# Weights of the feed-forward layer summed and quantised during self attention

**Trace summary.** The page is one execution under the profiler, slowest core; times in us unless marked ns, Lnnn a source line. Parts: engine busy times, 40 slices in busy tenths (PEclk is TensorE's granted clock), DMA queues, the critical chain, the costliest instruction groups (busy, mean ns, idle before and its releaser), DMA issues. The chain is left out here.

```text
span 224.4 us, 4387 instructions; the slowest of 8 cores (222.8 to 224.4 us)
## 1 busy us (share of the span) xinstructions
PE 195.5 (87%) x1426; PEld 148.9 (66%) x1426; DVE 159.0 (71%) x407; ACT 131.8 (59%) x399; POOL 118.7 (53%) x210
## 2 busy tenths in 40 slices
PE   1798999999999999999999898898647899489784
PEld 1576377756777787877788685696335567368672
DVE  1169757997798448779376886577978667839975
ACT  2100335765568766878677889959829485253650
POOL 0337536783669329547627886579937570102100
PEclk9999999999999999999999999999995899959999
DMA  5874951483032393000000480000000000000002
GB/s 124 193 245 140 210 142 38 99 255 84 0 94 67 62 315 103 0 4 0 0 3 0 110 272 1 4 0 0 3 0 0 1 3 0 0 3 0 1 0 93
DMA packets 13062, 14.99 MB, mean 67 GB/s; under 512 B 2672, under 2 KB 9584, under 8 KB 13040
## 3 DMA queue, kind: packets, MB, share of 16 engines
q1 hardware_dynamic: 12848, 14.46, 24.1%
q10 hardware_dynamic: 192, 0.26, 0.3%
HBM read 10.00 MB, written 0.52 MB: 47 GB/s over the span
## 5 line engine op out<-in xcount | busy, mean ns | idle before, releaser
L946 POOL TENSOR_SCALAR x_prob<-x_prob,x_rden 128x256 f32<-128x256 f32 x64 | 30.8, 494 | 19.2 <-DVE x_rden L1134 19.2
L373 POOL TENSOR_TENSOR s_rotated<-s_straight,s_crossed 128x512 f32<-128x512 f32 x16 | 20.4, 1275 | 19.0 <-DVE s_crossed L517 18.9
L381 POOL TENSOR_SCALAR s_prob<-s_prob,s_rden 128x128 f32<-128x128 f32 x32 | 18.4, 576 | 17.7 <-DVE s_rden L552 17.6
L1042 ACT ACTIVATE x_prob<-score,x_nmax 128x256 f32<-128x256 f32 x44 | 20.7, 492 | 8.4 <-DVE x_nmax L1129 8.4
L1270 PE MATMUL turned<-ident,x_prob 128*128 128x128 f32 x128 | 20.9, 289 | 0.7 <-POOL x_prob L946 0.7
L441 ACT ACTIVATE s_prob<-score,s_nmax 128x128 f32<-128x128 f32 x21 | 7.8, 372 | 23.1 <-DVE s_nmax L546 23.1
L1270 PEld LDWEIGHTS turned<-ident,x_prob 128*128 128x128 f32 x128 | 14.3, 144 | 6.3 <-issue 2.7
L546 DVE TENSOR_REDUCE s_nmax<-score 128x1 f32<-128x128 f32 (+1 forms) x42 | 12.9, 348 | 6.9 <-PE score L671 6.8
L633 PE MATMUL out_bank<-s_xt,s_wqk 128*128 128x256 f32 x64 | 16.8, 407 | 0.3 <-DVE s_crossed L517 0.2
L1129 DVE TENSOR_REDUCE x_nmax<-score 128x2 f32<-128x512 f32 x22 | 14.9, 679 | 1.7 <-PE pair L1254 1.7
L633 PE MATMUL pair<-s_xt,s_wqk 128*128 128x256 f32 x64 | 15.3, 381 | 0.6 <-DVE s_crossed L517 0.6
(11 more groups left out here) (220 smaller groups left out, 625.7 us busy)
## 6 DMA issues: line engine op xcount, KB each, us to landing
s_kq<-s_rotated SPq DMA_DIRECT2D x60, 64.0 KB, 2.1
s_wqk<-a_w_qk SPq DMA_DIRECT2D x8, 256.0 KB, 7.7
f_w_in<-f_w SPq DMA_DIRECT2D x2, 1024.0 KB, 8.8
s_wv<-a_w_v SPq DMA_DIRECT2D x2, 512.0 KB, 8.0
x<-x SPq DMA_DIRECT2D x2, 256.0 KB, 6.2
x<-a_w_o SPq DMA_DIRECT2D x1, 512.0 KB, 5.4
s_stage<-a_w_o SPq DMA_DIRECT2D x1, 512.0 KB, 7.1
x_prob<-c_w_k SPq DMA_DIRECT2D x1, 512.0 KB, 4.8
```

Source lines behind the costliest of these rows:

```text
L373: nc.gpsimd.tensor_tensor(rotated[:, g % 2, :, n % 2, :], straight[:, n % 2, :, :], crossed[:, n % 2, :, :], ALU.add).then_inc(rotated_don ...
L381: nc.gpsimd.tensor_scalar(pr[:, 0:P], pr[:, 0:P], rden[:, h % 4, 0:1], 1.0, ALU.mult, ALU.mult)
L946: last = nc.gpsimd.tensor_scalar(pr, pr, rden[:, h % 4, q:q + 1], 1.0, ALU.mult, ALU.mult)
L1042: last = nc.scalar.activation(prob[:, t % 4, at], s_bank(b, t)[:, at], ACT.Exp, bias=nmax[:, t % 4, q:q + 1], accum_out=den[:, t % 4, q:q ...
```

**Old kernel.**

- three runs, us: 242.64, 243.19, 227.7
- the profiled execution, us: 226.43
- its span on the slowest core, us: 224.4
- busy, us: PE / DVE / ACT / POOL: 195.5 / 159.0 / 131.8 / 118.7
- 40 to 125 us: PE / DVE / ACT / POOL: 83.92 / 62.30 / 60.77 / 53.18 of 85
- 140 to 145 us: 3.94 / 2.63 / 5.00 / 2.55 of 5
- 155 to 160 us: 3.32 / 4.79 / 4.03 / 5.00 of 5
- 160 to 165 us: 3.79 / 3.49 / 4.20 / 4.85 of 5
- 165 to 170 us: 1.88 / 4.33 / 1.62 / 1.13 of 5, TensorE's granted clock 0.89
- 170 to 175 us: 4.63 / 3.36 / 3.49 / 4.21 of 5, granted clock 0.50
- DMA, mean: 67 GB/s

**Task.**

```python
def act_quant(x):
    scale = 127.0 / jnp.clip(jnp.max(jnp.abs(x), axis=-1, keepdims=True), 1e-05)
    return jnp.clip(jnp.round(x * scale), -128, 127) / scale

def weight_quant(w):
    scale = 1.0 / jnp.clip(jnp.mean(jnp.abs(w)), 1e-05)
    return jnp.clip(jnp.round(w * scale), -1, 1) / scale
...
x = x + self_attention(_layernorm(x))          # 16 heads of 64, causal, rotary
x = x + cross_attention(_layernorm(x), ctx)    # 16 heads of 16
h = bit_linear(_layernorm(x), w1)              # 256 -> 1024
h = silu(depthwise_conv1d(h))                  # 3 taps along the sequence
x = x + bit_linear(h, w2)                      # 1024 -> 256
```

**Change tried.** The weights are loaded twice. The first copies go to memory of the keys and values of sequence 1 that is not yet written (second half of `kq1`, and `v_tok1`), and only their absolute sums are taken, in place, on ScalarE in steps 7 to 10 of sequence 0. The second copies are loaded to memory of sequence 0 that is no longer read (`kq0`, now kept to the end and called `spare`, and `v_tok0`); they are rounded, bounded and finished there in steps 3 to 15 of sequence 1, and the bf16 results lie in the first half of `spare`. SyncE issues the first loads ahead of the output weights, waits for the sums ahead of the moves of keys (1, 2), and issues the second loads before and after the cross attention's weights. The bounds and finishes are now in halves. Everything of this is removed from cross attention and the feed-forward part.

```diff
+        self.spare = sb("spare", [P, 4096])
+        self.w_abs, self.w_mean, self.w_scale = sb("w_abs", [P, 2, 2]), sb("w_mean", [P, 2]), sb("w_scale", [P, 2])
+        self.ones, self.minus_round, self.plus_round = sb("ones", [P, P]), sb("minus_round", [P, 1]), sb("plus_round", [P, 1])
...
-    kq = [sb(f"kq{b}", [P, H // 2, 2, T]) for b in range(B)]
+    kq = [core.spare[:, :].rearrange("p (a n t) -> p a n t", n=2, t=T), sb("kq1", [P, H // 2, 2, T])[:, :, :, :]]
...
+def forward_weights(nc, core, t, before):
+
+    F = 1024
+    ROUND = 1.5 * 2.0 ** 23
+    PIECES, HALVES = 4, 2
+
+    def sem(name):
+        return core.sem("g_" + name)
+
+    sources = [t["f_w1"].rearrange("(k p) n -> p k n", p=P), t["f_w2"].rearrange("(k p) n -> p k n", p=P)]
+    w_q = [core.spare[:, 1024 * n:1024 * n + 1024].bitcast(bf16).rearrange("p (k n) -> p k n", n=src.shape[2])
+           for n, src in enumerate(sources)]
+
+
+    v_flat = [v[:, :, :].rearrange("p t c -> p (t c)") for v in before.v_tok]
+    summed = [v_flat[1], before.kq[1][:, 4:8, :, :].rearrange("p a n t -> p (a n t)")]
+    rounded = [core.spare[:, 2048:4096], v_flat[0]]
+
+    w_abs, w_mean, w_scale, ones = core.w_abs, core.w_mean, core.w_scale, core.ones
+    minus_round, plus_round = core.minus_round, core.plus_round
+    sum_bank = core.y[:, T:T + 2]
+
+    consts_made = core.consts_made
+    sums_loaded = sem("sums_loaded")
+    weights_loaded = [sem(f"w{n + 1}_loaded") for n in range(2)]
+    w_abs_done = sem("w_abs_done")
+    w_sum_ready = sem("w_sum_ready")
+    w_step = sem("w_step")
+    w_rounded, w_bounded, w_quantised = ([sem(f"w{n + 1}_{done}") for n in range(2)]
+                                         for done in ("rounded", "bounded", "quantised"))
+
+    def half_of(w, half):
+
+        return w[:, F * half:F * half + F]
+
+    def matrix(flat, n):
+
+        return flat.rearrange("p (k n) -> p k n", n=sources[n].shape[2])
+
+    def sync(sp):
+        def load_for_sums():
+
+            for n in (1, 0):
+                sp.dma_start(matrix(summed[n], n), sources[n]).then_inc(sums_loaded, 16)
+
+        def wait_for_sums():
+
+            sp.wait_ge(w_abs_done, 2 * HALVES)
+
+        def load_again(n):
+
+            if n == 0:
+                sp.wait_ge(before.s_ready.sem, before.s_ready.after(0, 16))
+            else:
+                sp.wait_ge(before.pv_done.sem, before.pv_done.after(0, 16))
+            sp.dma_start(matrix(rounded[n], n), sources[n]).then_inc(weights_loaded[n], 16)
+
+        return load_for_sums, wait_for_sums, load_again
+
+    def gpsimd(pool):
+        def constants():
+
+            nc.gpsimd.memset(ones[:, :], 1.0).then_inc(consts_made, 1)
+            nc.gpsimd.memset(minus_round[:, :], -ROUND).then_inc(consts_made, 1)
+            nc.gpsimd.memset(plus_round[:, :], ROUND).then_inc(consts_made, 1)
+
+        def round_weights(n, piece):
+
+            if n == 0 and piece == 0:
+
+                pool.wait_ge(w_step, 2)
+            if piece == 0:
+                pool.wait_ge(weights_loaded[n], 16)
+            w = rounded[n][:, 512 * piece:512 * piece + 512]
+            nc.gpsimd.tensor_scalar(w, w, w_scale[:, n:n + 1], ROUND, ALU.mult, ALU.add).then_inc(w_rounded[n], 1)
+
+        return constants, round_weights
+
+    def scalar(act):
+        def sum_weights(n, half):
+
+            act.wait_ge(sums_loaded, 32)
+            w = half_of(summed[n], half)
+            nc.scalar.activation(w, w, ACT.Abs, accum_out=w_abs[:, half, n:n + 1]).then_inc(w_abs_done, 1)
+
+        def finish_weights(n, half):
+
+            if n == 0 and half == 0:
+                act.wait_ge(consts_made, 4)
+            act.wait_ge(w_bounded[n], half + 1)
+            flat = core.spare[:, 1024 * n:1024 * n + 1024].bitcast(bf16)
+            nc.scalar.activation(half_of(flat, half), half_of(rounded[n], half), ACT.Identity,
+                                 bias=minus_round[:, 0:1]).then_inc(w_quantised[n], 1)
+
+        return sum_weights, finish_weights
+
+    def vector(dve):
+        def mean_of_weights():
+
+            dve.wait_ge(w_sum_ready, 1)
+            nc.vector.tensor_scalar(w_mean[:, :], sum_bank, 1.0 / (D * F), 1e-5, ALU.mult,
+                                    ALU.max).then_inc(w_step, 1)
+            dve.wait_ge(w_step, 1)
+            nc.vector.reciprocal(w_scale[:, :], w_mean[:, :]).then_inc(w_step, 1)
+
+        def bound_weights(n, half):
+
+            w = half_of(rounded[n], half)
+            dve.wait_ge(w_rounded[n], PIECES // HALVES * (half + 1))
+            nc.vector.tensor_scalar(w, w, ROUND + 1.0, ROUND - 1.0, ALU.min, ALU.max).then_inc(w_bounded[n], 1)
+
+        return mean_of_weights, bound_weights
+
+    def tensor(pe):
+        def sum_weights(values):
+
+            pe.wait_ge(consts_made, 3)
+            pe.wait_ge(w_abs_done, 2 * HALVES)
+            pe.wait_ge(before.y_lo_done.sem, before.y_lo_done.after(0, values))
+            for half in range(HALVES):
+                last = nc.tensor.matmul(sum_bank, ones[:, :], w_abs[:, half, :], start=(half == 0),
+                                        stop=(half == HALVES - 1))
+            last.then_inc(w_sum_ready, 1)
+
+        def sums_read():
+
+            pe.wait_ge(w_step, 1)
+
+        return sum_weights, sums_read
...
-            for n in range(2):
-                sp.dma_start(w_in[n][:, :, :], sources[n]).then_inc(weights_loaded[n], 16)
...
+        W_SUM_STEP, W_BOUND_STEPS, W_FINISH_STEPS = 11, [6, 7, 13, 14], [7, 9, 14, 15]
...
             load_constants()
             for g in range(1, GROUPS):
                 moves(0, g)
+            load_for_sums()
             load_weights()
             for g in range(GROUPS):
+                if g == 2:
+                    wait_for_sums()
                 moves(1, g)
+            load_again(0)
             load_cross_weights()
+            load_again(1)
             load_cross()
             load_forward()
...
+                    if b == LAST and 3 <= h < 7:
+                        round_weights(0, h - 3)
+                    if b == LAST and 10 <= h < 14:
+                        round_weights(1, h - 10)
...
-                        round_weights(n // 4, n % 4)
...
+                    if b == 0 and 7 <= h < 11:
+                        sum_weights(1 - (h - 7) // 2, (h - 7) % 2)
+                    if b == LAST and h in W_FINISH_STEPS:
+                        finish_weights(*divmod(W_FINISH_STEPS.index(h), 2))
...
-                    if b == 0 and h == 10:
-                        sum_weights(0, 0)
-                    if b == 0 and h == 11:
-                        sum_weights(0, 1)
-                    if b == 0 and h == 12:
-                        sum_weights(1, 0)
-                    if b == 0 and h == 13:
-                        sum_weights(1, 1)
-                    if b == LAST and h == 7:
-                        finish_weights(0)
...
-            finish_weights(1)
...
+                    if b == 0 and h == W_SUM_STEP:
+                        mean_of_weights()
+                    if b == LAST and h in W_BOUND_STEPS:
+                        bound_weights(*divmod(W_BOUND_STEPS.index(h), 2))
...
-                    if b == LAST and h == 0:
-                        mean_of_weights()
-                    if b == LAST and h == 5:
-                        bound_weights(0)
...
-                    if b == LAST and h == 10:
-                        bound_weights(1)
...
+                    if b == 0 and h == W_SUM_STEP + 1:
+                        sums_read()
                     a_step(b, h, b == 0, True, b < LAST)
+                    if b == 0 and h == W_SUM_STEP:
+                        sum_weights((h - 5) // 2)
...
```

More of the change, by code:

```diff
@@ L126, with __init__ @@
 class SelfAttentionDone:
-    def __init__(self, moves, v_ready, v_done, exp_done, pt_act_done, pt_dve_done, y_lo_done, out_done):
+    def __init__(self, kq, v_tok, s_ready, pv_done, moves, v_ready, v_done, exp_done, pt_act_done, pt_dve_done,
+                 y_lo_done, out_done):
+        self.kq, self.v_tok, self.s_ready, self.pv_done = kq, v_tok, s_ready, pv_done
         self.moves, self.v_ready, self.v_done = moves, v_ready, v_done
@@ L770, in self_attention @@
     return Phase(sync, gpsimd, scalar, vector, tensor, DRAIN), SelfAttentionDone(
-        moves_done, v_ready, v_done, exp_done, pt_act_done, pt_dve_done, y_lo_done, out_done)
+        kq, v_tok, s_ready, pv_done, moves_done, v_ready, v_done, exp_done, pt_act_done, pt_dve_done, y_lo_done, out_done)
 def cross_attention(nc, memory, core, t, before):
@@ L1352, in cross_attention, with __init__ @@
         v_done, k_full_done, exp_done, pt_even_done, pt_odd_done, y_lo_done, out_done)
-def feed_forward(nc, memory, core, t, before, cross, out):
+class ForwardWeights:
+    def __init__(self, w_q, w_mean, quantised, minus_round, plus_round):
+        self.w_q, self.w_mean, self.quantised = w_q, w_mean, quantised
+        self.minus_round, self.plus_round = minus_round, plus_round
```

(52 more changed lines are left out.)

**Outcome.** New time over old: 1.0246, so slower.

The changed kernel is slower by 2.5%: 232.32 and 232.93 us against 227.49 and 227.7 us of the kernel before, ratio 1.0246 with a 95% interval of 1.0189 to 1.0302. (Of each kernel's four executions two more, of 242 to 246 us, had a lower clock on some cores and are left out.) The forecast was 226.5 us, about 1 us faster, with a range of 221 to 231 us: the change came out on the other side, and outside that range.

A forecast was written before the change was run, and what follows sets the result against it. The prediction took TensorE to set the pace through self attention (busy 83.9 of 85 us) and to wait in later cross attention. It summed 227.7 - 5 + 4.5, about 227, and took 226.5 us, range 221 to 231.

The forecast's parts named there:

- The wait, foreseen and mis-sized: Self attention, step 7: ScalarE, ready for the sums at 46.3 us, stands until about 52 us for their loads.
- the landing time: First loads, issued at 41.4 us: the same two megabytes needed up to 10.6 us to land, so about 52 us.
- The price of the wait: Self attention: TensorE loses about 3 us while ScalarE stands, and near 1 us more from the sums in the next steps.
- both terms behind it: TensorE has some 2.5 us of work in hand; the next steps hold 1.3 us of sums each, costing near 1 us.
- its way to the other side: Self attention: ScalarE's wait idles TensorE, its clock falls to 0.50, loss 8 us, time 231 us; slower by over 2%: 0.20.
- The sign for it: TensorE idle for over 3 us at ScalarE's wait, then clock 0.50, as from 170 to 175 us after such a gap.
- The gain: Cross attention: bounds, finishes and absolute sums leave, two TensorE waits of 1.68 and 1.21 us mostly go; about 5 us gained.
- Work for free time: Self attention: roundings, bounds and finishes fit into free time; ScalarE, VectorE and GpSimd have 23 to 32 us free each.
- The second loading: Self attention: it pushes the cross weights back by up to 3 us and may hold ScalarE once, 0.5 us lost.

**Why the prediction was wrong.**

**The cause.** The change is slower because ScalarE, in step 7 of the first sequence, waits for weights that were issued only 5 us before, and everything behind it in self attention waits with it. The wait was 3.8 to 8.5 us by core. With the sums two steps later, and nothing else changed, the ratio to before is 0.996 in place of 1.0246; with the loads 12 us earlier it is 0.996 too. With that load and that wait alone added to the old kernel it took 232.46 us, as long as the whole change; its longest wait, of 8.9 us, cost 6.9 us. In the change itself the stretch from step 5 to step 13 of the first sequence, in which the wait stands, took 8.4 us longer on the slowest core, the self attention of the second sequence 1.4 us longer and cross attention 4.2 us less, in sum 5.6 us. The time rose by some 5 us.

**The wait, foreseen and mis-sized.** The prediction named this wait. It let the weights land at 52 us, after 5.7 us of wait, and took 4 us for the loss: 3 us because TensorE had 2.5 us of work in hand, and 1 us for the sums behind the wait. The failed step is the landing time. On the slowest core the first sum began at 55.0 us, after 8.4 us of wait, and the stretch took 8.4 us longer. The prediction counted 10.6 us from the issue of the first load, at 41.4 us; it is the second that comes last, and it was issued at 42.18 us and took 12.8 us. The 10.6 us came from one core, and one landing was taken for all. In the same trace of the old kernel the second load took 8.7 to 11.7 us by core; in the changed kernel it took 8.0 to 12.8 us, and the first sums began 6 us apart (at 48.7 us on core 6, 55.0 us on core 1). The time is that of the slowest core. Why the longest landing grew from 11.7 to 12.8 us was not tested: at the new place another 1 MB of weights and the moves of keys follow in the queue, at the old one nothing did.

**The price of the wait, right by luck.** On core 5, which waited the foreseen 5.7 us, the loss was 3.9 us, as foreseen. But both terms behind it were off. In the old kernel with the load and the wait alone, 7.4 us of wait cost 3.3 us (core 0, clock 1.00), so TensorE rode out 4.1 us and not 2.5. In the changed kernel it rode out only 1.8, so the sums behind the wait, with what is made of them, cost 2.3 us and not 1. The two misses cancel.

**The clock.** The prediction kept TensorE's slower clock as its way to the other side: a loss of 8 us and a time of 231 us. That is what happened. On the cores that waited 7.4 us or more TensorE idled for 4.4 to 5.4 us, and its granted clock from 55 to 60 us was 0.50, or 0.68 on one core; 0.50 is 1.2 in place of 2.4 GHz. The price is read from the cores: up to a wait of 6.4 us the loss was 1.8 us less than the wait; on the four others it was from 0.5 us less to 0.5 us more than the wait. So the clock took 1.3 to 2.3 us. The sign for it was read too early: the prediction wanted over 3 us of idle time, and on core 0 TensorE idled for 3.3 us and the clock stayed at 1.00. The 3.1 us that it had found ahead of the fall in cross attention were two gaps, of 2.4 and 1.1 us. That TensorE falls to its idle clock after idling, and comes back with sustained work, is what the Trainium skill says (TensorE: Matmul & The Clock Gate, Part 1), and the trace agrees: on core 1, 0.50 from 55 to 60 us, 0.87 from 60 to 65, then 1.00. What was wrong is the weight: a named case with its time at the edge of the range was given 0.20.

**The gain.** Foreseen were 5 us from cross attention; it was 4.2 us, 61.3 to 57.1 us. The old kernel with its preparations there cut to 16 columns each lost 3.1 us of that stretch. The mechanism was right, and the size nearly; what gives the other 1.1 us is open.

**Work for free time.** The prediction let roundings, bounds and finishes fit into the free time of the second sequence, and put their cost at nothing. They cost 1.3 to 1.4 us: in the kernel with the later sums, cutting them to 16 columns took the rest of self attention from 58.9 to 57.5 us and the mean time from 226.0 to 224.5 us. An engine with 24 us free of 85 still has steps in which it is full. From 100 to 105 us ScalarE was busy 5.00 of 5 us and TensorE 4.44 with the whole instructions; with the small ones it was 4.30 and 5.00. In the changed kernel, for one, a finish of 1.17 us at 105.1 us stands between the cast of a cross weight and two outputs of cross attention's keys. Which of the three kinds of work holds TensorE was not tested apart.

**The second loading.** Foreseen were 0.5 us. With the second loading cut to 16 columns the ratio was 0.9965 against 0.996: nothing measurable in the time. On the cores that nothing else disturbed it was about 0.3 us of self attention.

**Why it is no faster without the wait.** With the loads earlier the stretches of the run add up, on the average of the cores, to +1.2 us (steps 5 to 13, with the sums), +1.7 (the rest of self attention), -3.6 (cross attention) and -0.6 us (the end), 1.3 us less; the slowest core's last output came 0.8 us earlier, at 220.6 against 221.4 us. So what the weights cost in cross attention is for the larger part paid in self attention, where TensorE sets the pace.

**What to carry to other kernels.**

A transfer that is moved with its consumer has to be timed anew where it lands: under the traffic of its new place, on all cores, and for the last core, since that one is the time. Put the consumer a little later or the issue a little earlier before anything else; here two steps of one head, or 12 us, were worth 6 us either way. And a mean of free time on an engine isn't room for a whole instruction in one step, above all not ahead of an engine that is busy 5.00 of 5 us.

**What the runs showed of the hardware that was not expected.**

Issue times 1.7 us apart became landings 6 us apart. In the changed kernel the cores that issued the first load of the weights to be summed at 40.01 and 40.16 us (each in its own time) had ScalarE wait 3.8 and 4.2 us for them, and those at 41.31 to 41.74 us had it wait 7.4 to 8.5 us. The early one draws first, as the stretches of cores 6, 1 and 7 show, in this order (behind the length of the stretch stands TensorE's busy time; the last three numbers are its granted clock, the busy share of the DMA engines and GB/s):

```profile
42.50:45.00 2.50, 2.50 (x17) 1.71 (x16) 2.08 (x8) 2.42 (x7) 2.08 (x3) 1.00 1.01 324
45.00:47.50 2.50, 2.50 (x12) 1.40 (x10) 2.50 (x7) 0.00 (x0) 1.62 (x2) 1.00 1.03 411
```

```profile
42.50:45.00 2.50, 2.50 (x18) 1.84 (x17) 2.26 (x8) 1.74 (x6) 1.90 (x4) 1.00 0.22 21
45.00:47.50 2.50, 2.50 (x18) 1.59 (x17) 2.09 (x6) 1.57 (x6) 1.56 (x3) 1.00 0.98 285
...
52.50:55.00 2.50, 0.00 (x0) 0.00 (x0) 0.00 (x0) 0.04 (x1) 0.00 (x0) 0.90 1.01 353
```

```profile
42.50:45.00 2.50, 2.50 (x18) 1.83 (x17) 2.09 (x7) 1.74 (x6) 1.90 (x4) 1.00 0.15 24
45.00:47.50 2.50, 2.50 (x19) 1.74 (x18) 2.09 (x7) 1.75 (x6) 1.74 (x3) 1.00 0.94 285
```

In each of the pairs 0 and 1, 2 and 3, 4 and 5, 6 and 7 it is the core that issued first that waited less. The Trainium skill (HBM Reference, Specifications (TRN2)) says that the two cores of a pair share one memory's bandwidth, about 358 GB/s for each with both streaming. The trace fits with it in the sum and not in the shares: from 45 to 47.5 us, each in its own time, the pair of cores 6 and 7 drew 411 and 285 GB/s, 696 together, the larger part on the core that had issued first; core 1 drew 353 GB/s at the end of its load. That the sharing is what spreads the landings was not tested; it stays open.

A hole that is a little shorter doesn't save the clock. In the kernel with the loads 12 us earlier, core 5's TensorE is busy 10.0 of the 15 us from 155 to 170 us, against 9.0 on the slowest core before, and its longest gap there is 2.0 us, against 2.4. Yet its clock stays at 0.50 for two stretches, where before it was 0.50 for one; its cross attention takes 59.6 us in place of 57.3 or less on six other cores:

```profile
160.00:165.00 5.00, 2.50 (x22) 1.92 (x21) 3.96 (x15) 1.86 (x6) 1.62 (x3) 1.00 0.00 0
165.00:170.00 5.00, 3.30 (x24) 2.84 (x25) 3.79 (x9) 3.95 (x15) 2.79 (x6) 0.79 0.00 0
170.00:175.00 5.00, 4.33 (x28) 2.01 (x27) 2.27 (x5) 2.22 (x8) 2.17 (x3) 0.50 0.00 0
175.00:180.00 5.00, 5.00 (x27) 4.02 (x26) 2.49 (x6) 2.04 (x8) 2.94 (x6) 0.50 0.02 5
```

Two of the eight cores had it in that execution. Cores 4 and 6, with the same gaps to 0.01 us some 0.2 us later in their own time, had 0.53 from 170 to 175 us and 1.00 in the next stretch; what decides between the two was not tested. Core 5 is the one that ended last there, so here the clock of one core took from the time a part of what the mean of the cores had gained.
